# Expert weights spread over the partitions by DMA through DRAM, and the second bias added in VectorE's product

**Profiler page.** The page is one execution under the profiler, slowest core; times in us unless marked ns, Lnnn a source line. Parts: engine busy times, 40 slices in busy tenths (PEclk is TensorE's granted clock), DMA queues, the critical chain, the costliest instruction groups (busy, mean ns, idle before and its releaser), DMA issues. The chain is left out here.

```text
span 3014.8 us, 61122 instructions
## 1 busy us (share of the span) xinstructions
PE 2748.8 (91%) x18503; PEld 2062.5 (68%) x18503; DVE 2239.9 (74%) x4276; ACT 2180.2 (72%) x5745; POOL 1742.5 (58%) x1696
## 2 busy tenths in 40 slices
PE   6995999899988999799988999799997898999998
PEld 4674777677766777577767777577774786666666
DVE  4547988688887888588877888588873545676766
ACT  2443888688886888588877888588882445776775
POOL 1446877677777777677777777677770440010100
PEclk8996999899998999899998999899998998999999
DMA  1002000000001000000001000000001000000000
GB/s 32 1 1 66 7 7 6 24 20 6 5 5 33 13 6 6 23 20 6 6 4 33 13 6 6 3 20 6 6 4 44 1 1 1 1 1 1 0 0 14
DMA packets 43575, 34.36 MB, mean 11 GB/s; under 512 B 9517, under 2 KB 40035, under 8 KB 42595
## 3 DMA queue, kind: packets, MB, share of 16 engines
q1 hardware_dynamic: 43363, 32.32, 3.7%
HBM read 21.81 MB, written 1.05 MB: 8 GB/s over the span
## 5 line engine op out<-in xcount | busy, mean ns | idle before, releaser
L1005 ACT ACTIVATE loc_ex<-loc_sm,loc_mx 128x160 f32<-128x160 f32 (+1 forms) x1536 | 624.4, 411 | 1.4 <-DVE loc_mx L1173 0.9
L1404 POOL TENSOR_TENSOR loc_ex<-loc_ex,loc_rr 128x1024 f32<-128x1024 f32 x192 | 363.7, 1895 | 265.4 <-DVE loc_rr L1147 263.7
L1378 POOL TENSOR_TENSOR loc_qk<-loc_qk,loc_rn 128x512 f32<-128x512 f32 x384 | 398.8, 1070 | 171.9 <-DVE loc_rn L1098 171.8
L1367 POOL TENSOR_TENSOR loc_qk<-loc_qk,loc_t 128x512 f32<-128x512 f32 x384 | 476.3, 1268 | 4.3 <-DVE loc_t L1116 4.3
L740 PE MATMUL banks<-loc_wh,loc_xh 128*128 128x512 f32 x576 | 294.5, 511 | 103.1 <-POOL loc_wl L1355 92.8
L951 ACT ACTIVATE loc_sq<-banks 128x512 f32<-128x512 f32 x384 | 226.1, 595 | 156.2 <-PE banks L740 151.0
L968 ACT ACTIVATE loc_pT<-banks 128x512 f32<-128x512 f32 x384 | 227.0, 591 | 132.9 <-PE banks L752 132.8
L1114 DVE TENSOR_TENSOR loc_qk<-banks,loc_tab 128x512 f32<-128x512 f32 x384 | 263.5, 686 | 76.0 <-ACT loc_sq L951 72.2
L1159 DVE TENSOR_TENSOR loc_sm<-banks,cst 128x960 f32<-128x960 f32 (+3 forms) x288 | 286.4, 995 | 21.8 <-PE banks L820 21.7
L1173 DVE TENSOR_REDUCE loc_mx<-loc_sm 128x6 f32<-128x960 f32 (+3 forms) x288 | 287.1, 997 | 9.1
L1005 ACT ACTIVATION_READ_ACCUMULATOR loc_ex<-loc_sm,loc_mx 128x1 f32 x1536 | 293.3, 191 | 0.0
(11 more groups left out here) (249 smaller groups left out, 6446.2 us busy)
## 6 DMA issues: line engine op xcount, KB each, us to landing
loc_wraw<-L_ffn_Wqkv SPq DMA_DIRECT2D x6, 1536.0 KB, 6.5
loc_Vb<-loc_V SPq DMA_DIRECT2D x288, 32.0 KB, 1.9
loc_wo<-L_ffn_Wo SPq DMA_DIRECT2D x6, 512.0 KB, 4.3
loc_w<-L_ffn_W SPq DMA_DIRECT2D x6, 341.0 KB
moe_w<-L_ffn_W SPq DMA_DIRECT2D x1, 1024.0 KB
out<-otok SPq DMA_DIRECT2D x4, 256.0 KB, 2.5
cst<-shape_tables SPq DMA_DIRECT2D x1, 829.0 KB, 4.4
loc_w<-L_ffn_W SPq DMA_DIRECT2D x6, 128.0 KB
```

What stands on the lines that cost most here:

```text
L1005: last = nc.scalar.activation(ex[:, jt % 2, i, lo:W + P], sm[:, i // 2, i % 2, lo:W + P], ACT.Exp, bias=mx[:, jt % 2, i:i + 1], accum_out= ...
L1367: g.tensor_tensor(x, x, t2[:, s, :, :], ALU.add).then_inc(join_in.sem, 1)
L1378: g.tensor_tensor(x, x, rn[:, jn % 2, at:at + 8].unsqueeze(2).broadcast_to([P, 8, DH]), ALU.mult)\
L1404: g.tensor_tensor(e, e, inv.unsqueeze(2).broadcast_to([P, 8, P]), ALU.mult).then_inc(p_in.sem, 1)
```

**Starting point.**

- time before, median of 3 runs: 3016.46 us (3008.92 to 3017.84)
- time of the profiled execution: 3016.63 us
- its span in the profile: 3014.8 us
- mean granted TensorE clock over the span: 0.955
- first to last matmul of `spread`'s first line: 2537.1 to 2999.4 us
- stretch 2783 to 2906 us, inside the experts: TensorE busy: 115.71 of 123.00 us
- the same stretch: ScalarE / VectorE busy: 86.69 / 82.76 us
- the same stretch: granted clock, DMA share: 0.99, 0.00

**Task.**

```python
for r in range(R):
    flat = cur.reshape(-1, h)
    logits = flat @ Wg[r] + bg[r]
    vals, idx = jax.lax.top_k(logits, TOPK)          # TOPK = 2
    w = jax.nn.softmax(vals, axis=-1)
    cw = jnp.sum(jax.nn.one_hot(idx, E, dtype=flat.dtype) * w[..., None], axis=1)
    hmid = jax.nn.gelu(jnp.einsum('nh,ehf->enf', flat, W1) + b1[:, None, :])
    y = jnp.einsum('enf,efh->enh', hmid, W2) + b2[:, None, :]
    out = jnp.einsum('ne,enh->nh', cw, y)
    cur = cur + out.reshape(b, s, h)
```

**Change tried.**

`cwT`, the 4 x 512 tile of weights, is copied once from PSUM by ScalarE. The DMA queue of SyncE stores it to a scratch tensor in DRAM, waits for that, and then issues four loads, each of which reads one row of 2 KB for all 128 partitions into `cb[:, e, :]` (256 KB each), after the unit before is done. The eight matmuls of `spread`, its four copies on ScalarE, the three matmuls of `dl`, VectorE's split of the weights and the sum that started `acc` are gone. b2 lies with features on the partitions, and VectorE's product of an expert's output and its weights becomes (output + b2) x weights in one scalar_tensor_tensor. `acc` starts from the residual and the first expert's part.

```diff
--- before.py
+++ after.py
@@ -178,25 +178,43 @@
         th = sb("moe_tanh", [P, NT, E], c)
         gt, ge = sb("moe_gt", [P, NT, E, E], c), sb("moe_ge", [P, NT, E, E], c)
         rank, tot = sb("moe_rank", [P, NT, E], c), sb("moe_total", [P, NT], c)
-        cwh, cwl = (sb(f"moe_weightsT{m}", [E, S], c, F32R) for m in "hl")
-        b2h, b2l = (sb(f"moe_b2{m}", [E, P], c, F32R) for m in "hl")
-        pick = sb("moe_pick", [E, E, P], c, F32R)
+        cwT = sb("moe_weightsT", [E, S], c)
         cb = sb("moe_spread", [P, E, S], c)
         acc, part = sb("moe_acc", [P, S], c), sb("moe_part", [P, S], c)
         wh_in, wl_in = sem("moe_wh_in", c), sem("moe_wl_in", c)
         y_in, hl_in = sem("moe_y_in", c), sem("moe_hl_in", c)
         z_done, th_done, cw_done = sem("z_done", c), sem("th_done", c), sem("cw_done", c)
         y_done, self_v = sem("y_done", c), sem("moe_self_v", c)
-        cwh_in, acc_in = sem("cwh_in", c), sem("acc_in", c)
-        gate = Ring(c, nc, "gate", [psum[0]], (2 + E) * B, (2 + E) * B)
+        acc_in, cw_out, cw_seen = sem("acc_in", c), sem("cw_out", c), sem("cw_seen", c)
+        cb_in = [sem(f"cb_in{e}", c) for e in range(E)]
+        gate = Ring(c, nc, "gate", [psum[0]], 2 * B, 2 * B)
         hid = Ring(c, nc, "hid", psum[1:5], E * FC * B, E * FC * B)
         ye = Ring(c, nc, "ye", psum[5:7], E * B, E * B)
-        dl = Ring(c, nc, "dl", [psum[7]], B, B)
+
+        @block.sync
+        def _(sp):
+            def unit(r, b):
+                i = r * B + b
+                sp.wait_ge(gate.free[0], 2 * i + 2)
+                sp.dma_start(o["weights"][b, :, :], cwT[:, :]).then_inc(cw_out, 16)
+                sp.wait_ge(cw_out, 16 * i + 16)
+                sp.sem_inc(cw_seen, 1)
+                wait(sp, y_done, i)
+                for e in range(E):
+                    sp.dma_start(cb[:, e, :], o["weights"][b, e:e + 1, :].broadcast_to([P, S])).then_inc(cb_in[e], 16)
...
-                def spread(e):
-                    bank, q, full, free = gate_c.next()
-                    wait(pe, free, q)
-                    nc.tensor.matmul(bank[:, :], pick[:, e, :], cwh[:, :], start=True, stop=False)
-                    nc.tensor.matmul(bank[:, :], pick[:, e, :], cwl[:, :], start=False, stop=True).then_inc(full, 1)
-
                 hidden(0)
                 hidden(1)
                 bank, q, full, free = gate_c.next()
@@ -245,26 +257,17 @@
                 last.then_inc(full, 1)
                 outputs(0)
                 hidden(2)
-                spread(0)
-                bank, q, full, free = dl_c.next()
-                wait(pe, free, q)
-                for k, (a, x) in enumerate(((b2h, cwh), (b2h, cwl), (b2l, cwh))):
-                    last = nc.tensor.matmul(bank[:, :], a[:, :], x[:, :], start=(k == 0), stop=(k == 2))
-                last.then_inc(full, 1)
                 outputs(1)
-                spread(1)
                 hidden(3)
-                spread(2)
                 outputs(2)
-                spread(3)
                 outputs(3)
...
                 act.wait_ge(full, q + 1)
-                nc.scalar.activation(cwh[:, :], bank[0:E, :], ACT.Copy).then_inc(cwh_in, 1)
-
-                def spread(e):
-                    bank, q, full, free = gate_c.next()
-                    act.wait_ge(full, q + 1)
-                    wait(act, y_done, i)
-                    nc.scalar.activation(cb[:, e, :], bank[:, :], ACT.Copy).then_inc(free, 1)
-
+                wait(act, cw_out, 16 * i)
+                nc.scalar.activation(cwT[:, :], bank[0:E, :], ACT.Copy).then_inc(free, 1)
                 hidden(2)
-                spread(0)
-                spread(1)
                 hidden(3)
-                spread(2)
-                spread(3)
...
-                bank, q, full, free = gate_c.next()
-                dve.wait_ge(cwh_in, i + 1)
-                v.tensor_tensor(cwl[:, :], bank[0:E, :], cwh[:, :].bitcast(F32), ALU.subtract).then_inc(free, 1)
+                gate_c.next()
                 low(2)
                 ys = yT[:, b, 1:S + 1]
                 for e in range(E):
-                    _, sq, _, sfree = gate_c.next()
-                    if e == 0:
-                        bank, q, full, free = dl_c.next()
-                        dve.wait_ge(full, q + 1)
-                        v.tensor_tensor(acc[:, :], bank[:, :], ys, ALU.add).then_inc(free, 1)
                     bank, q, full, free = ye_c.next()
-                    dve.wait_ge(sfree, sq + 1)
+                    dve.wait_ge(cb_in[e], 16 * i + 16)
                     dve.wait_ge(full, q + 1)
-                    v.tensor_tensor(part[:, :], bank[:, :], cb[:, e, :], ALU.mult).then_inc(free, 1)
+                    v.scalar_tensor_tensor(out=part[:, :], in0=bank[:, :], scalar=b2[:, e:e + 1], in1=cb[:, e, :],
+                                           op0=ALU.add, op1=ALU.mult).then_inc(free, 1)
                     dve.wait_ge(free, q + 1)
                     if e + 1 < E:
-                        v.tensor_tensor(acc[:, :], acc[:, :], part[:, :], ALU.add).then_inc(acc_in, 1)
+                        v.tensor_tensor(acc[:, :], ys if e == 0 else acc[:, :], part[:, :], ALU.add).then_inc(acc_in, 1)
                         if e == 0:
                             low(3)
                         dve.wait_ge(acc_in, (E - 1) * i + e + 1)
...
-            b2, wg, bg = sb("moe_b2", [E, P]), sb("moe_wg", [P, R, E]), sb("moe_bg", [P, R, E])
+            b2, wg, bg = sb("moe_b2", [P, E]), sb("moe_wg", [P, R, E]), sb("moe_bg", [P, R, E])
...
+    weights = nc.dram_tensor("expert_weights", (B, E, S), F32).ap()
```

More of the change, by code:

```diff
@@ L189, in experts, with body @@
         y_done, self_v = sem("y_done", c), sem("moe_self_v", c)
-        cwh_in, acc_in = sem("cwh_in", c), sem("acc_in", c)
-        gate = Ring(c, nc, "gate", [psum[0]], (2 + E) * B, (2 + E) * B)
+        acc_in, cw_out, cw_seen = sem("acc_in", c), sem("cw_out", c), sem("cw_seen", c)
+        cb_in = [sem(f"cb_in{e}", c) for e in range(E)]
+        gate = Ring(c, nc, "gate", [psum[0]], 2 * B, 2 * B)
         hid = Ring(c, nc, "hid", psum[1:5], E * FC * B, E * FC * B)
         ye = Ring(c, nc, "ye", psum[5:7], E * B, E * B)
-        dl = Ring(c, nc, "dl", [psum[7]], B, B)
         block = c.enter_context(nc.Block())
+        @block.sync
[9 more added lines that the diff above has]
+                    sp.dma_start(cb[:, e, :], o["weights"][b, e:e + 1, :].broadcast_to([P, S])).then_inc(cb_in[e], 16)
+            def body(r):
+                for b in range(B):
+                    unit(r, b)
+            body(0)
+            with sp.Fori(1, R) as r:
+                body(r)
         @block.tensor
         def _(pe):
-            gate_c, hid_c, ye_c, dl_c = gate.cursor(), hid.cursor(), ye.cursor(), dl.cursor()
+            gate_c, hid_c, ye_c = gate.cursor(), hid.cursor(), ye.cursor()
             def unit(r, b):
@@ L247, in unit @@
                 hidden(2)
-                spread(0)
-                bank, q, full, free = dl_c.next()
-                wait(pe, free, q)
-                for k, (a, x) in enumerate(((b2h, cwh), (b2h, cwl), (b2l, cwh))):
-                    last = nc.tensor.matmul(bank[:, :], a[:, :], x[:, :], start=(k == 0), stop=(k == 2))
-                last.then_inc(full, 1)
                 outputs(1)
-                spread(1)
                 hidden(3)
-                spread(2)
                 outputs(2)
-                spread(3)
                 outputs(3)
             def body(r):
-                for cur in (gate_c, hid_c, ye_c, dl_c):
+                for cur in (gate_c, hid_c, ye_c):
                     cur.begin(r)
@@ L325, in _ @@
             nc.scalar.activation(w1h[:, :, :], w1[:, :, :], ACT.Copy).then_inc(wh_in, 1)
-            nc.scalar.activation(b2h[:, :], b2[:, :], ACT.Copy)
             nc.scalar.activation(w2h[:, :, :, :], w2[:, :, :, :], ACT.Copy).then_inc(wh_in, 1)
@@ L415, in _ @@
             dve.wait_ge(wh_in, 2)
-            nc.vector.tensor_tensor(b2l[:, :], b2[:, :], b2h[:, :].bitcast(F32), ALU.subtract)
-            nc.vector.tensor_copy(pick[:, :, :], ident[0:E, 0:E].unsqueeze(2).broadcast_to([E, E, P]))
             nc.vector.tensor_tensor(w2l[:, :, :, :], w2[:, :, :, :], w2h[:, :, :, :].bitcast(F32), ALU.subtract)\
@@ L432, in unit @@
                     pool.wait_ge(y_done, i - B + 1)
-                wait(pool, gate.full[0], (2 + E) * (i - 1) + 1)
+                wait(pool, gate.full[0], 2 * (i - 1) + 1)
                 y = yT[:, b, 1:S + 1]
@@ L1435, in _, with net @@
             layers(pool, unit)
-def net(nc, ins, out, consts, place):
+def net(nc, ins, out, consts, place, weights):
     ctx = ExitStack()
@@ L2075 @@
             a = a.view(np.uint8)
-        if name in ("L0_ffn_ln_g", "L0_ffn_ln_b", "L0_ffn_b2"):
+        if name in ("L0_ffn_ln_g", "L0_ffn_ln_b", "L0_ffn_b2", "L1_ffn_b2"):
             a = np.ascontiguousarray(a.T)
@@ L2088 @@
     out = nc.dram_tensor("out", (B, S, P), F32, kind="ExternalOutput").ap()
```

(3 more changed lines are left out.)

**Outcome.** New time over old: 0.9851, so faster.

The changed kernel took 2969.57 us (median of 4 runs, 2967.10 to 2972.43), the kernel before 3015.72 us beside it (3008.92 to 3017.84). The ratio is 0.9851, with a 95% interval of 0.9833 to 0.9869: 46 us, or 1.5%, faster. The profiled execution of the changed kernel took 2969.75 us, with a span of 2968.0 us and a granted TensorE clock of 0.954.

What follows compares the result with a forecast made beforehand. The prediction took TensorE's queue to bound the experts: 1.46 + 0.75 + 0.65 = 2.9 us a unit, 46 us in 16 units, so 2970 us, with a range of 2960 to 2986.

Steps and rivals of the forecast that it cites:

- TensorE sets the pace in the experts: Where the change acts, TensorE is busy 115.7 of 123 us, so matmuls taken out of its queue should shorten a unit.
- The four copies on ScalarE and the two operations on VectorE: Copies and VectorE operations that go: not the bottleneck, predicted to give nothing.
- the two groups there: Between hidden(2) and hidden(3): spread(0) with three bias matmuls, 1.46 us a unit; one further spread, estimated at 0.75.
- 0.65 us a unit for the last two spreads: Ahead of outputs(3), which hangs on expert 3's last low half: of the two spreads' 1.6 us only about 0.65 gained.
- The path through DRAM: Weights' copy to first product: store and load at 2.5 us each, some 0.3 us of waits, in time by about a us.
- the rival, late or disturbing transfers: Store and loads taking 12 us instead of 5: outputs(2) waits over 4 us a unit, about 3035 us; slower: 0.07.

**Why the prediction was right, and where one of its terms was not.**

**The main cause of the measured 46 us: TensorE's queue is shorter.** The prediction argued that TensorE sets the pace in the experts, and that the matmuls which spread the weights and sum the biases cost their time where TensorE does not wait. That held. With seven of the eleven removed matmuls of a unit put back where they stood, doing nothing of use, the kernel took 3004.4 us instead of 2969.6: 35 us of the 46. The four copies on ScalarE and the two operations on VectorE that went gave nothing by their own time, as predicted: that kernel still lacks them.

**The step from the last hidden(2) matmul to hidden(3).** The prediction took 1.46 and 0.75 us for the two groups there, 2.2 us a unit. In the two traces the stretch went from 5.32 us (2713.35 to 2718.67) to 2.95 us (2671.87 to 2674.82), 2.37 us. The size was right; the missing 0.17 us lay in the twelve matmuls of outputs(1) between the groups, which took 2.66 us from first to last before and 2.49 us after. Each removed matmul multiplies 4 rows only, but was no cheaper than one of 128: two of them held the queue for 0.74 us beyond the ordinary step of 0.23, and the weight load of one took 181 ns beside 191 ns for 128 rows (line, engine, operation, out<-in, count, busy us, mean ns, idle us before and what ended it):

```profile
L229 PEld LDWEIGHTS banks<-moe_hiddenh,moe_w2h 128*128 128x128 f32 x252 | 48.1, 191 | 26.6 <-issue 12.1 <-DVE moe_hiddenl L345 5.9
...
L236 PEld LDWEIGHTS banks<-moe_weightsTh,moe_pick 4*128 4x128 f32 x64 | 11.6, 181 | 22.5 <-issue 16.9 <-ACT moe_spread L307 5.6
```

The Trainium skill, "TensorE: Matmul & The Clock Gate", LDWEIGHTS (loading the stationary operand), says that "it's the 128 columns that matter" and not the rows. The trace agrees, with 181 ns beside 191.

**The term that was mis-sized: 0.65 us a unit for the last two spreads.** The prediction let outputs(3) start as soon as the last low half of expert 3 was there, and counted 0.65 us of gain from that. It gained almost nothing there. From the first matmul of hidden(3) to the first of outputs(3) it was 7.29 us before and 7.23 us after, 0.06 us a unit. With the four matmuls of this part put back, the kernel took 2965.9 us, no more than without them. What was missed: outputs(3) also needs the PSUM bank of expert 1, and VectorE frees that with expert 1's product, which it takes up only after the last low half. The trace of the kernel before showed it already, in VectorE's product:

```profile
2725.13 0.68 DVE L392 TENSOR_TENSOR moe_part<-banks,moe_spread 128x512 f32<-128x512 f32 x1
```

It ended at 2725.81 us, and outputs(3) began at 2725.96. When VectorE took that product ahead of the low halves, TensorE's wait fell from 1.6 to 0.9 us a unit and the kernel took 2957.2 us. So a unit gained 2.3 us and not 2.9, 37 us in 16 units and not 46.

**What filled the sum up: 9.5 us that the prediction did not have.** Two units of the kernel before, the first of rounds 2 and 3, took 34.6 and 33.9 us instead of 29.5, with VectorE idle for 3.0 to 3.1 us and again for 1.2 us, without a releaser, just after its loop jumped back. In the changed kernel VectorE's loop is shorter and lies at other instructions, and the two long units are gone. That was a side effect. With the changed kernel's work, but ten memsets that put the start of the loop's code back at its old place and six in each unit that lengthened it to 275 instructions, the idle time returned (2.5 and 1.2 us at the first return) and the two units took 30.9 and 31.3 us instead of 27.0 each. With the six alone they took 27.0. So the time of 2970 us was met by 37 us from the expected cause and about 9 us from one that was not expected. That the two errors cancelled was luck: without the second, 3015.7 - 37 is about 2979 us, inside the stated range of 2960 to 2986 but not its middle.

**The path through DRAM.** The prediction estimated 5.3 us from the end of the copy to the landed weights, in time by about a us. The trace has 5.2 us, and the first product starts at 2675.72 us, 0.9 us behind the landing. The two parts were off in opposite ways: the store with its wait took 1.5 us and a load 3.7 us, where 2.5 us had been taken for each. With the transfers made once instead of 16 times the kernel took 2967.6 us against 2969.6, and its stretch of 15 units was 0.6 us shorter, so the rival, late or disturbing transfers, cost next to nothing here. The Trainium skill, "DMA: Bandwidth & Descriptors", Anatomy of one DMA — SWDGE (gpsimd) path, puts a transfer that GpSimd issues at about 2.0 us plus its bytes at 436 GB/s, by which 256 KB would be an estimated 2.6 us. The loads here are issued by SyncE, four in a row, and took the measured 3.7 us, so that figure does not carry over.

**What remains of the stall.** The Trainium skill, "Runtime: NRT & Kernel Launch", Instruction fetch mechanics, says that code is fetched in blocks of 256 instructions, and that a taken branch whose target is outside the two blocks at hand stalls until it is fetched. The traces agree, if the instructions are counted with those that only wait for or set a semaphore. In both kernels that stalled, the second idle time, of 1.2 us, stands ahead of the loop's tenth instruction. Suppose that a block begins there. Then the loop before the change, 267 instructions long, reaches into a third block by its last two instructions, and the one of 275 instructions at the same start by its last ten; these two stalled. The loop of 275 instructions that begins ten earlier ends with the last instruction of the second block, and the loops of 251 instructions, at the place they have in the changed kernel and 24 and 48 instructions further on, touch two blocks, one and two; these four did not stall. So a loop that touches three blocks stalled at each return, and one that touches at most two did not, in all six. Another jump fits: at the end of a local-attention layer VectorE's program goes back 524 instructions, more than two blocks, and in all ten traces no instruction followed for 2.8 to 3.2 us, four times in each. The place of the border is an estimate that these traces give, and no run put a loop elsewhere to test it. That the second idle time is the fetch of the next block is argued and not shown, and why the first was 2.5 to 2.8 us in one kernel and 3.0 to 3.1 us in the other stays open.

**What to carry to other kernels.**

A removed instruction gives back its time only up to the next wait of its engine. So before counting it, list everything that the next instruction waits for, the freeing of its buffer as well as its data, and look where the freeing instruction stands in its own engine's order. A round trip through DRAM can replace matmuls with a selecting matrix where the result is not needed for some 5 us. And when a loop's units are compared, look at each of them: long ones at the returns of the loop can appear or go with a few instructions more or less in or ahead of it. Here ten one-column memsets ahead of the loop made the difference.

**What the runs showed of the hardware.**

- An idle time of 2.5 to 3.1 us, and a second of 1.2 us ahead of the loop's tenth instruction, on VectorE after a jump back over 267 or 275 instructions, at both returns of the loop. It did not come with 275 instructions that began ten earlier, nor with 251 at three places.
- In both long units TensorE stood idle for 3.5 to 3.6 us, and some microseconds of its work behind that ran at a granted clock of 0.50, with matmuls 0.43 us apart instead of 0.23: from its first matmul on in the one, 1.1 us later in the other. The idle time of up to 1.63 us ahead of outputs(3), in every unit of the changed kernel, cost no clock: it was 1.00 over the 15 units.
- Matmuls of 4 rows among those of 128 gave no saving: two of them held TensorE's queue for 0.74 us beyond the ordinary step, where two ordinary steps are 0.46 us.
- Four loads of 256 KB each, every one reading one row of 2 KB for 128 partitions, landed 3.0 to 5.2 us after their issue (median 3.7), with issues 0.43 us apart.
- scalar_tensor_tensor with a PSUM operand and a scalar from each partition took 0.75 us for 128x512 float32 where tensor_tensor took 0.69, so adding the bias in the product cost 0.06 us.
